# Moving the second half-block's row sums behind two projections, and turning a mask with 80 rows and columns, in a graph attention kernel

## The chip, the cores and the metric

One core of one Trainium2 chip runs the whole kernel. The metric is the device time of one execution in microseconds; lower is better. The kernel before takes 1788.64 us as the median of three runs (1787.53 to 1791.92).

## The reference, cut to what matters

```python
row_zero = exp_v.sum(-1) == 0
q_exp = jnp.where(row_zero[..., None], 0.0, q[:, None, :])
self_feat = jnp.concatenate([exp_v, q_exp], axis=-1) @ W_self.T + b_self
output = self_feat
for d in range(2):
    A = adj_f if d == 0 else jnp.swapaxes(adj_f, 1, 2)
    A = A[:, :, :20, :]                       # 20 key nodes, 11 labels
    cond = A.sum(-1);  vb = A @ w_bias + b_bias
    kv = self_feat[:, :20]
    qh, kh = self_feat @ Wq[d].T + bq[d], kv @ Wk[d].T + bk[d]     # 16 heads of 32
    aff = einsum('bnhd,bmhd->bnhm', qh, kh) / sqrt(32)
    aff = where(cond[:, :, None, :] > 0, aff, NEG) + vb[:, :, None, :]
    out_t = einsum('bnhm,bmf->bnhf', softmax(aff), kv)
    output += einsum('bnhf,hgf->bnhg', out_t, Wout[d]) + bout[d]
return exp_v + relu(output)
```

The input x is 128 batches x 128 nodes x 512 features in f32. For direction 1 the mask is read from the same array with rows and columns exchanged, so a block that arrives as 80 key rows (4 batches x 20 keys) by 128 nodes has to be transposed.

## The kernel before, in words

The kernel runs in three stages, one program for each engine, and each engine works strictly through its own list; semaphores tie the lists together.

Stage 1 (prepare_weights) transposes and folds the weights. At its end VectorE, ScalarE and GpSimd also prepare the key rows of the first two half-blocks: nodes_t (transposed x), nodes_h and nodes_l (its high and low parts). GpSimd makes nodes_l at L320 and counts it in kv_low, which stage 2 calls x_low.

Stage 2 (keys_and_values) works through the 128 batches in eight half-blocks of 16 batches, that is 320 columns (16 batches x 20 keys). For one half-block n there are four features (PE at L978, 12 matmuls each of 128x320, in three passes of high and low parts), one sums matmul (PE at L984, two instructions: the sum of each x row over all features, to find rows of zeros), and sixteen projections, eight for keys and eight for values (L978 again). The features of half-block n+1 are worked in between the projections of half-block n. Who feeds whom:

- add_chunks (GpSimd, L821) adds the four feature chunks of x; sums waits for its counter chunks_added.
- sums is read by nonzero (VectorE, L697), which makes kv_nz. conditions (GpSimd, L797) makes kv_rc from it, and features_out (VectorE, L707) adds kv_rc to a feature in PSUM. ScalarE (L873) takes the high part of the result, and feature_low (GpSimd, L804) the low part, counted in f_low. The projections of a half-block begin with a wait for its four f_low.
- key_out (ScalarE, L889) takes a key out of PSUM and its DMA stores it; by_biases (ScalarE, L902) and by_conditions (GpSimd, L829) multiply it, and constant_sums (VectorE, L726 and L731) sums the products. On VectorE nonzero of the next half-block stands ahead of these sums in the list; on GpSimd two by_conditions stand ahead of conditions.
- Six PSUM banks are used in turn; function free waits for the reader of a bank's earlier contents.

The order on PE is written out in one_half (L1002). Before its loop PE does sums and all four features of half-block 0. In half-block 0 it then does sums and the first feature of half-block 1 before it waits for f_low and does the projections 0, 1, 2, 3. In later half-blocks sums stands after projection 1 and the first feature after projection 2. On GpSimd the list at the start is: add_chunks of half-block 0 (already done at that time), conditions of half-block 0, its four feature_low, and then add_chunks of half-block 1.

Stage 3 (window_loop) goes through 64 pairs of batches, with four pairs in flight. In every second step of the 64 PE runs turn_mask (L1849): it transposes tile m1r, the direction-1 mask of four batches, into PSUM, where ScalarE copies it out (place_masks, L1704). m1r has 128 partitions, of which 80 hold the mask (L1361) and the other 48 are set to zero once by early_clear (GpSimd, L1392). turn_mask stands between the second part of turn_weights (L1832, 128x128 transposes) and the third part of generate (L1772, matmuls on 32 rows of the array).

Of the kernel before, what the change touches and what calls it, by code (L numbers as in the profile page):

```python
# [8 lines left out]
F32 = mybir.dt.float32  # L9
# [4 lines left out]
P = 128  # L14
# [23 lines left out]
def due(count):  # L38

    return not (isinstance(count, int) and count <= 0)  # L40
# [524 lines left out]
def keys_and_values(nc, sb, sem, bank, v):  # L565

    B, F, C, NG, KB, KBLOCKS, HB, MH, HALF, DH, SCALE = (v[n] for n in (
        "B", "F", "C", "NG", "KB", "KBLOCKS", "HB", "MH", "HALF", "DH", "SCALE"))
# [57 lines left out]
    def slot_bank(par, slot):  # L626
        return bank[(SLOTS * par + slot) % RING][:, 0:HALF]

    def x_cols(ap, j, par):
        return ap[:, j, par * HALF:par * HALF + HALF]  # L630

    def halves(eng, body):

        def one_block(blk, last):
            first = isinstance(blk, int) and blk == 0
            body(blk, 2 * blk, 0, first, False, last)
            body(blk, 2 * blk + 1, 1, False, last, last)

        blocks(eng, KBLOCKS, one_block)
# [312 lines left out]
    def tensor_program(pe):  # L952
        def free(n, par, slot, first, last):

            a = SLOTS * par + slot
            while True:
                a -= RING
                ago, s = divmod(a, SLOTS)
                m = n + (ago - par)
                projected = s in PROJ_SLOT  # L960
                if first and ago < par and projected:
                    if a < -SLOTS:
                        return
                    continue
                if last and ago == par and not projected:
                    continue
                break
            if projected:
                pe.wait_ge(kv_out, 2 * NK * m + PROJ_SLOT.index(s) + 1)
            elif s == SUM_SLOT:  # L970
                pe.wait_ge(nz_done, m + 2)
            else:
                pe.wait_ge(feat_out, C * (m + 1) + FEAT_SLOT.index(s) + 1)

        def three(dst, wh, wl, mh, ml):
            for j in range(C):
                for k, (a, b) in enumerate(((wh, mh), (wh, ml), (wl, mh))):
                    mm = nc.tensor.matmul(dst, a(j), b(j), start=(j == 0 and k == 0), stop=(j == C - 1 and k == 2))  # L978
            return mm

        def sums(n, par):

            pe.wait_ge(chunks_added, (C - 1) * (n + 1))
            nc.tensor.matmul(slot_bank(1 - par, SUM_SLOT), ones[:].bitcast(F32), chunk_sum[:],  # L984
                             start=True, stop=True).then_inc(pe_sum, 1)

        def features(n, par, jo):

            if jo == 0:
                pe.wait_ge(x_low, C * n + C)  # L990
            three(slot_bank(1 - par, FEAT_SLOT[jo]),
                  lambda j: ws_h[:, j, jo * P:jo * P + P], lambda j: ws_l[:, j, jo * P:jo * P + P],
                  lambda j: x_cols(xh, j, par), lambda j: x_cols(xl, j, par)).then_inc(pe_feat, 1)

        def projection(n, par, p):

            m, c = p // C, p % C
            three(slot_bank(par, PROJ_SLOT[p]),
                  lambda j: wkv_h[:, m, j, c * P:c * P + P], lambda j: wkv_l[:, m, j, c * P:c * P + P],
                  lambda j: fh[:, par, j, :], lambda j: fl[:, par, j, :]).then_inc(pe_kv, 1)  # L1000

        def one_half(blk, n, par, first, last, tail):  # L1002
            def project(p):
                free(n, par, PROJ_SLOT[p], first, last)
                projection(n, par, p)

            def next_sums():
                if not last:
                    free(n, par, SUM_SLOT, first, last)
                    sums(n + 1, 1 - par)  # L1010

            def next_features(jo):
                if not last:
                    free(n, par, FEAT_SLOT[jo], first, last)
                    features(n + 1, 1 - par, jo)

            if first:
                next_sums()
                next_features(0)
            pe.wait_ge(f_low, C * (n + 1))  # L1020
            project(0)
            project(1)
            if not first:
                next_sums()
            project(2)
            if not first:
                next_features(0)
            project(3)
            next_features(1)
            project(4)  # L1030
            next_features(2)
            project(5)
            next_features(3)
            for p in range(6, 2 * NK):
                project(p)

        pe.wait_ge(v["wkv_low"], 2 * DIRS * C)
        sums(0, 0)
        features(0, 0, 0)
        features(0, 0, 1)  # L1040
        pe.wait_ge(nz_done, 1)
        features(0, 0, 2)
        pe.wait_ge(feat_out, 1)
        features(0, 0, 3)
        halves(pe, one_half)

    return sync_program, vector_program, gpsimd_program, scalar_program, tensor_program


def window_loop(nc, sb, sem, bank, low_banks, v):  # L1050

    B, N, F, C, NG, L, DH, WH, NW = (v[n] for n in ("B", "N", "F", "C", "NG", "L", "DH", "WH", "NW"))
    ws_h, ws_l, a_rows, key_tile = (v[n] for n in ("ws_h", "ws_l", "a_rows", "key_tile"))
    identity, identity_b = v["identity"], v["identity_b"]
# [4 lines left out]
    UN = HU * NG  # L1059
    HM = H * NG  # L1060
    NO = DIRS * C
    EDGE = 4
# [13 lines left out]
    vb = sb("vb", [P, N], F32)  # L1076
    cn = sb("cn", [P, N], F32)
    m0s = sb("m0s", [P, EDGE, NG], F32)
    m1r = sb("m1r", [P, N], F32)
    nzm = sb("nzm", [P, AGES, P], BF16)  # L1080
    sums = sb("sums", [P, 2], F32)
    nzf = sb("nzf", [P, WIN], F32)
# [24 lines left out]
    set_once = sem("set_once")  # L1107
# [17 lines left out]
    pe_m1 = sem("pe_m1")  # L1125
# [19 lines left out]

    OUT, TURN = bank[6], bank[7]
    MASK = low_banks[:, 0, 2 * UN:2 * UN + EDGE * NG]
    MASK_TURN = low_banks[:, 0, 2 * UN:2 * UN + P]
    ROUNDS = ((0, 1, 2), (3, 4, 5), (6, 7))
    NR = len(ROUNDS)  # L1150

# [55 lines left out]
    def gone(t):  # L1207

        if isinstance(t.k, int):
            return sum(len(rounds(Pair(u // 4, u % 4))) for u in range(min(t.n, PAIRS + AGES - 1)))  # L1210
        return NR * t.n - 4
# [102 lines left out]
    def nonzero_rows(dve, p):  # L1314
        dve.wait_ge(summed, 2 * p.n + 2)
        if p.back(4).real():
            dve.wait_ge(c_scaled, 2 * (p.n - 4) + 2)
            dve.wait_ge(pe_e, p.n - 3)
        nc.vector.tensor_scalar(nzf[:, p.ring:p.ring + 2], sums[:], 0.0, None, ALU.not_equal).then_inc(nz_ready, 1)
        spread = nzm[:, p.c % AGES, 0:2 * ZK].rearrange("p (b z) -> p b z", z=ZK)  # L1320
        nc.vector.tensor_scalar(spread[:, :, 2:ZK], sums[:].unsqueeze(2).to_broadcast([P, 2, 2]), 0.0, None,
                                ALU.not_equal).then_inc(nz_ready, 1)

    def shape_of(d):
        return edges[d].shape[0], edges[d].shape[1]
# [17 lines left out]
    def total_and_mask(dve, g, d):  # L1343
        R, X = shape_of(d)
        place = 2 * g + (1 - d if isinstance(g, int) and g == 0 else d) + 1
        dve.wait_ge(weighed, place)
        nc.vector.tensor_reduce(vb[0:R, 0:X], edges[d][:].bitcast(F32), AX.X, ALU.add).then_inc(bias_sum[d], 1)
        nc.vector.tensor_scalar(cn[0:R, 0:X], cn[0:R, 0:X], 0.0, MASKED, ALU.is_le, ALU.mult).then_inc(masked, 1)
        dve.wait_ge(bias_sum[d], g + 1)
        dve.wait_ge(masked, place)  # L1350
        if d == 0:

            if due(g):
                dve.wait_ge(mask_set, 2 * g)
            o = m0s[:].rearrange("p b m -> p (b m)")
        else:

            if due(g):
                dve.wait_ge(pe_m1, g)
            o = m1r[0:EDGE * NG]  # L1360
        nc.vector.scalar_tensor_tensor(out=o, in0=vb[0:R, 0:X], scalar=bb[0:R, :], in1=cn[0:R, 0:X],  # L1361
                                       op0=ALU.add, op1=ALU.add).then_inc(m_done[d], 1)

# [11 lines left out]
        total_and_mask(dve, 0, d)  # L1375

    def early_flags(dve):
        dve.wait_ge(set_once, 4)
        nonzero_rows(dve, Pair(0, 0))

    def row_sums(act, p):
# [7 lines left out]
        row_sums(act, Pair(0, n))  # L1389

    def early_clear(pool):
        pool.memset(m1r[:], 0.0).then_inc(set_once, 1)  # L1392
        pool.memset(nzm[:], 0.0).then_inc(set_once, 1)
        pool.wait_ge(set_once, 2)
        for b in range(2):
            pool.memset(nzm[:, :, ZK * b:ZK * b + 2], 1.0).then_inc(set_once, 1)

# [354 lines left out]
    def tensor_program(pe):  # L1752
# [96 lines left out]
        def turn_mask(t):  # L1849

            pe.wait_ge(gen_taken, gone(t.back(-2)) - 1)
            pe.wait_ge(m_done[1], t.half + 1)
            nc.tensor.transpose(MASK_TURN, m1r[:], identity[:]).then_inc(pe_m1, 1)

        def last_scored(t):

# [92 lines left out]
```

## Time and profile before

| | before |
|---|---|
| median of the runs | 1788.64 us |
| the profiled execution's own time | 1788.13 us |
| its span, first to last instruction | 1786.3 us |
| mean granted TensorE clock | 0.993 |
| PE busy | 1750.2 us (98%) |
| VectorE busy | 1111.3 us (62%) |
| ScalarE busy | 943.8 us (53%) |
| GpSimd busy | 799.2 us (45%) |
| share of PE in the chain that ended last | 95% |

Times in the views count from the start of the span. PE is the matmul row of TensorE, PEld its loading of weights, DVE is VectorE, ACT ScalarE, POOL GpSimd, SP the queue that issues most DMAs. "PEclk" is the granted TensorE clock as a share of its full 2.4 GHz. The chain of waits is followed back from the last instruction; a piece in it is what released the next piece.

### The profile page before, as it was taken

To read this page: it belongs to the slowest core of one execution; us is meant where nothing else is said; L and a number is where in the kernel's file an instruction comes from. 1 tells how busy PE (TensorE), PEld (TensorE's weight loads), DVE (VectorE), ACT (ScalarE), POOL (GpSimd) and SP (SyncE) were. 2 spreads that over 40 slices of the span, in tenths; PEclk is the share of its full clock that TensorE was granted. 3 is DMA by queue.
4 is the path that set the end of the run, shared out by engine and by line. 5 is a ranking of instruction groups with operands and counts; after the bars stand their busy time and mean duration, and the time that the engine had idled before them with its cause. 6 is when DMAs were issued, how large, how long until landed. Compare 5 with 4: busy or idle time off the path is not lost.

```text
span 1786.3 us, 44644 instructions
## 1 busy us (share of the span) xinstructions
PE 1750.2 (98%) x14424; PEld 1586.4 (89%) x14424; DVE 1111.3 (62%) x1811; ACT 943.8 (53%) x1645; POOL 799.2 (45%) x718
## 2 busy tenths in 40 slices
PE   8899999979999999999999999999999999999997
PEld 5799999968889998899888889988899988998896
DVE  2566766766666666666666666666666666666633
ACT  2344444435555555555555555555555555555543
POOL 0455554314444444444444444444444444444444
PEclk9999999989999999999999999999999999999999
DMA  6133333565556474656555555565556456565422
GB/s 202 47 89 90 89 101 104 146 141 143 154 151 187 137 192 135 179 153 174 146 164 155 156 154 156 155 162 155 164 156 177 139 173 175 147 174 155 123 83 94
DMA packets 291516, 258.07 MB, mean 144 GB/s; under 512 B 105968, under 2 KB 221936, under 8 KB 291312
## 3 DMA queue, kind: packets, MB, share of 16 engines
q1 hardware_dynamic: 277920, 244.97, 49.5%
q10 hardware_dynamic: 13392, 10.51, 1.8%
q8 instruction: 112, 1.84, 0.4%
q14 instruction: 92, 0.75, 0.1%
HBM read 199.25 MB, written 56.10 MB: 143 GB/s over the span
## 4 chain that ended last, share of the span: by engine, by line
PE 95%; SPq 1%; DMA 1%; ACT 1%; DVE 1%; issue 1%; POOL 0%; ACTq 0%; DVEq 0%; POOLq 0%
PE bank L1798 31%; PE bank L1817 21%; PE low_banks L978 10%; PE low_banks L1772 10%; PE bank L1840 9%; PE bank L978 5%; PE bank L1832 4%; PE bank L1792 2%; PE bank L488 2%; SPq L672 1%; PE bank L1847 1%; PE low_banks L464 1%; DMA stage<-in_L_cond_Wq 0%; PE bank L504 0%; DMA zc<-z_dram 0%
## 5 line engine op out<-in xcount | busy, mean ns | idle before, releaser
L1798 PE MATMUL bank<-kx,xt_main 128*128 128x160 f32 x4096 | 603.7, 301 | 0.0
L1798 PEld LDWEIGHTS bank<-kx,xt_main 128*128 128x128 f32 x4096 | 579.2, 192 | 3.1
L1696 ACT ACTIVATE wtt<-bank 128x384 f32<-128x384 f32 x252 | 109.2, 433 | 522.5 <-PE bank L1832 522.4
L1637 POOL TENSOR_TENSOR res<-res,xk 128x512 f32<-128x512 f32 x126 | 161.1, 1279 | 416.7 <-ACT res L1676 416.7
L1517 DVE TENSOR_TENSOR sc<-bank,masks 128x320 f32<-128x320 f32 x256 | 125.9, 492 | 323.5 <-PE bank L1798 323.5
L1683 ACT ACTIVATE kx<-low_banks 128x1920 f32<-128x1920 f32 (+1 forms) x193 | 305.2, 1582 | 27.1 <-PE low_banks L1772 27.0
L1619 POOL TENSOR_TENSOR sc<-sc,mx 128x640 f32<-128x640 f32 x128 | 160.3, 1273 | 303.0 <-DVE mx L1529 303.0
L1817 PE MATMUL bank<-ws_h,xh_main 128*128 128x512 f32 x512 | 220.8, 431 | 3.5 <-DVE res L1550 3.5
L1817 PE MATMUL bank<-ws_h,xl_main 128*128 128x512 f32 x512 | 203.5, 397 | 0.0
L1772 PE MATMUL low_banks<-key_tile,a_rows 32*128 32x160 f32 (+3 forms) x4288 | 198.3, 312 | 4.8 <-DMA key_tile<-k_dram 3.0
L1817 PE MATMUL bank<-ws_l,xh_main 128*128 128x512 f32 x512 | 201.7, 394 | 0.0
L1772 PEld LDWEIGHTS low_banks<-key_tile,a_rows 32*128 32x128 f32 x4288 | 152.6, 185 | 37.4 <-issue 37.4
L1613 POOL TENSOR_TENSOR xl_main<-xt_main,xh_main 128x512 fp32r<-128x512 f32 x128 | 164.4, 1284 | 27.5 <-ACT xh_main L1665 27.2
L1840 PE MATMUL bank<-vbd,wtt 128*128 128x128 f32 x1280 | 173.6, 283 | 1.5 <-ACT wtt L1696 1.5
L1628 POOL TENSOR_TENSOR wt<-sc,rs 128x640 f32<-128x640 f32 x128 | 163.3, 1276 | 12.1 <-DVE rs L1536 11.5
L1840 PEld LDWEIGHTS bank<-vbd,wtt 128*128 128x128 f32 x1280 | 153.3, 192 | 12.7 <-issue 12.2
L1550 DVE TENSOR_TENSOR res<-bank,res 128x512 f32<-128x512 f32 x128 | 88.5, 692 | 112.7 <-PE bank L1840 106.6
L1534 DVE TENSOR_REDUCE sm<-sc 128x32 f32<-128x640 f32 x128 | 104.9, 820 | 79.4 <-ACT sc L1688 79.4
L75 DVE STREAM_TRANSPOSE xt_main<-rows_main 128x256 f32<-128x256 f32 x256 | 142.6, 617 | 0.0
L1817 PEld LDWEIGHTS bank<-ws_h,xh_main 128*128 128x128 f32 x512 | 96.3, 188 | 28.8 <-issue 10.3
L1817 PEld LDWEIGHTS bank<-ws_h,xl_main 128*128 128x128 f32 x512 | 96.1, 188 | 23.0
L1832 PE MATMUL bank<-identity,wt 128*128 128x128 f32 x630 | 109.8, 272 | 1.0 <-ACT wtt L1696 1.0
(150 smaller groups left out, 2920.2 us busy)
## 6 DMA issues: line engine op xcount, KB each, us to landing
rows_main<-in_x SPq DMA_DIRECT2D x256, 128.0 KB, 3.8
xs<-in_x SPq DMA_DIRECT2D x64, 512.0 KB, 4.9
xk<-in_x SPq DMA_DIRECT2D x64, 512.0 KB, 4.0
res<-c_dram SPq DMA_DIRECT2D x64, 512.0 KB, 5.7
out<-res SPq DMA_DIRECT2D x128, 256.0 KB, 3.3
adj<-in_mask_BxSxSx_ik SPq DMA_DIRECT2D x32, 440.0 KB, 5.4
adj<-in_mask_BxSxSx_ik SPq DMA_DIRECT2D x128, 110.0 KB
vbd<-v_dram SPq DMA_DIRECT2D x768, 10.0 KB
```

The costliest lines, as they stand in the source:

```text
L75: return eng.transpose(dst, src.rearrange("p t (r j) -> p t r j", j=NQ)[:, :, :, j])
L978: mm = nc.tensor.matmul(dst, a(j), b(j), start=(j == 0 and k == 0), stop=(j == C - 1 and k == 2))
L1613: pool.tensor_tensor(xl[:, :, b, :], xt[:, :, p.ring + b, :], xh[:, :, b, :].bitcast(F32), ALU.subtract).then_inc(x_low, 1)
L1619: pool.tensor_tensor(s, s, mx[:, b, :].unsqueeze(2).to_broadcast([P, DIRS * H, NG]), ALU.subtract).then_inc(s_shifted, 1)
L1628: pool.tensor_tensor(wt[:, b, :].rearrange("p (h m) -> p h m", m=NG), sc[:, p.ring + b, :].rearrange("p (h m) -> p h m", m=NG), rs[:, b, : ...
L1637: pool.tensor_tensor(res[:, p.par, b, :], res[:, p.par, b, :], xk[:, p.par, b, :], ALU.add).then_inc(res_ready, 1)
L1683: nc.scalar.activation(taken(t, g), generated(t, g), ACT.Copy).then_inc(gen_taken, 1)
L1772: mm = nc.tensor.matmul(low_banks[:, r, i * w:i * w + w], a_rows[s, C * d + 2 * hh + c, j, :], key_tile[s, t.par, c, lo * NG:hi * NG], sta ...
L1798: mm = nc.tensor.matmul(dst, xt[:, j, p.ring + b, :], kx[:, t.par, :, 2 * j:2 * j + 2, w * NG:w * NG + NG] .rearrange("p r c m -> p c r m" ...
L1817: mm = nc.tensor.matmul(out_bank(p, b), a, m[:, j, :], start=(j == 0 and k == 0), stop=False)
L1832: mm = nc.tensor.transpose(turn_bank(p, b, part)[:, (c - lo) * P:(c - lo) * P + P], wt[:, b, c * P:c * P + P], identity[:])
L1840: mm = nc.tensor.matmul(out_bank(p, b)[:, 3 * c * DH:(3 * c + SLOTS) * DH], wtt[:, b, c, :], vbd[:, p.par, c, :, b * DH:b * DH + DH], star ...
```

## The change

In half-block 0 the sums of half-block 1 are put after projection 1, where all other half-blocks have them. The first feature of half-block 1 stays ahead of projection 0. The tile m1r gets 80 partitions in place of 128; it is no longer cleared, the counts of set_once fall by one, and turn_mask transposes 80 rows against the 80x80 corner of the identity, into 80 columns of PSUM.

```diff
             if first:
-                next_sums()
                 next_features(0)
             pe.wait_ge(f_low, C * (n + 1))
             project(0)
             project(1)
-            if not first:
-                next_sums()
+            next_sums()
             project(2)
...
-    m1r = sb("m1r", [P, N], F32)
+    m1r = sb("m1r", [EDGE * NG, N], F32)
...
-    MASK_TURN = low_banks[:, 0, 2 * UN:2 * UN + P]
...
-            o = m1r[0:EDGE * NG]
+            o = m1r[:]
...
-        dve.wait_ge(set_once, 4)
+        dve.wait_ge(set_once, 3)
...
-        pool.memset(m1r[:], 0.0).then_inc(set_once, 1)
         pool.memset(nzm[:], 0.0).then_inc(set_once, 1)
-        pool.wait_ge(set_once, 2)
+        pool.wait_ge(set_once, 1)
...
-            nc.tensor.transpose(MASK_TURN, m1r[:], identity[:]).then_inc(pe_m1, 1)
+            nc.tensor.transpose(MASK, m1r[:], identity[0:EDGE * NG, 0:EDGE * NG]).then_inc(pe_m1, 1)
```

## Rows read from the trace of the kernel before

**Rows 1.** Windows: length; busy PE, PEld, DVE, ACT, POOL; PEclk, DMA share, GB/s.

```profile
67.00:75.00 8.00, 7.93 (x54) 7.51 (x52) 3.69 (x10) 1.41 (x3) 5.18 (x7) 1.00 0.01 2
77.24:84.50 7.26, 4.44 (x15) 4.04 (x16) 0.68 (x3) 0.00 (x0) 2.61 (x3) 0.53 0.00 0
...
154.00:330.00 176.00, 176.00 (x1194) 175.21 (x1193) 120.22 (x169) 75.32 (x160) 87.78 (x116) 1.00 0.38 105
345.00:386.00 41.00, 31.20 (x307) 29.91 (x306) 29.96 (x48) 15.47 (x31) 9.62 (x9) 0.86 0.59 134
450.00:1700.00 1250.00, 1250.00 (x10825) 1122.37 (x10823) 799.39 (x1327) 721.66 (x1212) 580.64 (x462) 1.00 0.57 158
```

**Rows 2.** Waits of PE from 74 to 345 us: total, times, longest.

```profile
PE low_banks L984 <- POOL chunk_sum L821: 5.1, 1, 5.1
```

**Rows 3.** Chain of waits, 60 to 200 us: start, length, engine, output, line.

```profile
71.41 1.77 PE bank L978 x12
...
76.34 0.86 POOL kv_fl L804
...
80.06 1.44 PE low_banks L984 x2
81.50 3.14 PE bank L978 x12
...
121.60 0.54 PE bank L984 x2
```

**Rows 4.** Timeline of PE, 66 to 135 us: start, length, instruction.

```profile
74.62 0.31 PE L978 MATMUL low_banks<-nodes_h,ws_l 128*128 128x320 f32 x1
...
84.48 0.31 PE L978 MATMUL low_banks<-kv_fh,wkv_h 128*128 128x320 f32 x1
```

**Rows 5.** Timeline of POOL, 52 to 125 us.

```profile
54.20 3.35 POOL L320 TENSOR_TENSOR nodes_l<-nodes_t,nodes_h 128x320 fp32r<-128x320 f32 x4 [1.89 <-ACT nodes_h L419]
...
78.22 1.79 POOL L821 TENSOR_TENSOR chunk_sum<-chunk_sum,nodes_t 128x320 f32<-128x320 f32 x2
...
89.48 3.08 POOL L797 TENSOR_TENSOR kv_rc<-kv_nz,kv_cbb 128x320 f32<-128x320 bf16 x4
```

**Rows 6.** Timeline of DVE, 66 to 125 us.

```profile
81.54 0.49 DVE L697 TENSOR_SCALAR kv_nz<-low_banks 128x320 bf16<-128x320 f32 x1 [4.11 <-PE low_banks L984]
...
122.17 0.49 DVE L697 TENSOR_SCALAR kv_nz<-bank 128x320 bf16<-128x320 f32 x1 [0.24 <-PE bank L984]
```

**Rows 7.** Windows: a stretch of stage 1 with a pause of PE.

```profile
14.73:20.00 5.27, 4.43 (x6) 2.04 (x7) 0.69 (x1) 0.00 (x0) 0.00 (x0) 1.00 1.02 331
```

**Rows 8.** Chain of waits, 325 to 400 us, where the second stage ends.

```profile
344.87 0.52 ACT kv_kst L889
```

**Rows 9.** Chain of waits, 845 to 935 us: one turn_mask.

```profile
875.06 0.11 PE low_banks L1853
```

**Rows 10.** Timeline of PE around that turn_mask.

```profile
871.44 0.50 PE L1817 MATMUL bank<-ws_h,xh_main 128*128 128x512 f32 x1
871.78 0.39 PE L1817 MATMUL bank<-ws_l,xh_main 128*128 128x512 f32 x1
...
874.68 0.38 PE L1832 MATMUL bank<-identity,wt 128*128 128x128 f32 x2
874.90 0.27 PE L1853 MATMUL low_banks<-identity,m1r 128*128 128x128 f32 x1
```

**Rows 11.** Timeline of the weight loads (PEld) there.

```profile
874.79 0.14 PEld L1853 LDWEIGHTS low_banks<-identity,m1r 128*128 128x128 f32 x1
875.10 0.58 PEld L1772 LDWEIGHTS low_banks<-key_tile,a_rows 32*128 32x128 f32 x16 [0.17 <-issue]
```

**Rows 12.** Instructions of line 1853: duration min/median/max, first and last start.

```profile
L1853 PE MATMUL low_banks<-identity,m1r x32: 272/272/273, 372.1 to 1699.1; 128*128 128x128 f32 x32
```

**Rows 13.** Timeline of POOL, 318 to 336 us.

```profile
324.87 0.20 POOL L1392 MEMSET m1r<- 128x128 f32 x1
...
330.29 0.50 POOL L837 TENSOR_TENSOR kv_zz<-kv_zs,kv_zz 128x160 fp32r<-128x160 f32 x1 [4.54 <-ACT kv_zz L910]
```

## The prediction

> **What bounds the kernel now.** The windows say where PE is short of work [rows 1]. In the third stage it is busy in all of 1250.00 us from 450 to 1700, and in the second stage in all of 176.00 us from 154 to 330: there the time is the sum of what PE streams. From 77.24 to 84.50 it is busy for 4.44 us of 7.26 at a granted clock of 0.53, though the eight microseconds ahead ran at 1.00. The waits of PE from 74 to 345 us name the cause: one wait of 5.1 us, of the sums matmul for chunk_sum on GpSimd, and no other at all [rows 2]. So the reader is to see a single hole at the start of the second stage, and a third stage where a shorter PE instruction is worth its own length.
>
> The chain of waits shows what fills the hole [rows 3]. The last feature of half-block 0 passes PE, DVE and ACT and ends in feature_low on GpSimd, 76.34 to 77.20. Only behind that does GpSimd add chunks for half-block 1, and its last pair of adds ends at 78.22 + 1.79 = 80.01 [rows 5]. PE starts sums at 80.06, and because the clock has fallen (0.53, close to the 1.2 GHz level) sums takes 1.44 us where 0.54 is usual, and the first feature of half-block 1 takes 3.14 us where twelve such matmuls take 1.77 at full clock [rows 3].
>
> **The moved sums.** PE's own pitch is 1.77 / 12 = 0.147 us for one 128x320 matmul. The last matmul of the last feature of half-block 0 starts at 74.62 [rows 4]. In the changed list the next instruction is the first feature of half-block 1. Its x_low was complete at 54.20 + 3.35 = 57.55 [rows 5], and function free asks for no wait there. So it starts at 74.62 + 0.147 = 74.77 at full clock, and its last matmul ends at 74.77 + 11 x 0.147 + 0.31 = 76.70. Then PE waits for the fourth f_low, which comes at 77.20 as before, since nothing on its way is touched. sums began 0.05 us after its releaser; I add that, and 0.11 us because the weights of the first matmul are not loaded ahead (0.50 against 0.39 us for such a matmul in rows 10): 77.36. Before, projection 0 began at 84.48 [rows 4]. That is 7.12 us earlier. The sums now come between projections 1 and 2 and cost 0.54 us there [rows 3], so from projection 2 on PE is 7.12 - 0.54 = 6.58 us earlier.
>
> Is chunks_added ready by then? Projections 0 and 1 take 2 x 1.77, so PE reaches sums at 77.36 + 3.54 = 80.90; the adds end at 80.01. There is no wait, with 0.9 us to spare. Behind sums only the remaining projections are queued on PE; if the adds were late, they would all be late by as much.
>
> Does the clock hold? The pause left is 77.36 - 76.70 = 0.7 us. From 14.73 to 20.00 PE is busy for 4.43 of 5.27 us, a pause of 0.84 us, and the clock is 1.00 [rows 7]. I take full clock.
>
> Who waits for the later sums? nonzero stands first in DVE's list, ahead of the constant sums. It ran at 81.54 [rows 6]; now about 80.90 + 0.54 + 0.1 = 81.5 to 82.0. On GpSimd conditions ran at 89.48, 5.0 us behind projection 0's start [rows 5]; now that is 77.36 + 5.0 = 82.4, when kv_nz is just there. The constant sums of half-block 0 wait for nonzero and are up to 1 us later against PE than they were. That is the order of every later half-block: in half-block 1 sums is at 121.60 and nonzero at 122.17 [rows 3, 6], and with it PE does not pause once from 154 to 330 [rows 1]. I cost it at nothing; without that cover it would cost its 1 us.
>
> Does the shift reach the end? PE leaves the chain at 344.87, where key_out of the last half-block takes over [rows 8]; that work, its stores and the loads behind them start from PE's projections, not from a fixed time. From 345 to 386 PE is busy for 31.20 of 41.00 us [rows 1], so the stretch is set by others, but all of them move with it. I take the whole 6.58 us.
>
> **The mask.** turn_mask runs 32 times [rows 12], and takes 0.11 us of PE's path [rows 9]. Its matmul streams the identity, 128 columns before and 80 after. If the pitch goes with the columns, it becomes 0.11 x 80 / 128 = 0.07, 0.04 us less; the first turn, at 372.1, lies in the stretch that others set, so 31 x 0.04 = 1.2 us. The weight load still has 128 columns, and here it runs ahead, under the transposes before it (its start at 874.79 is 0.11 us ahead of the matmul, rows 10 and 11). No row shows a load of 80 rows, so its price has two ends. Below: if the load sets the pitch, the gain is 0. Above: at 875.10 the next load, of 32 rows, does not run ahead, with 0.17 us idle before it [rows 11]. If the load of 80 rows waited in the same way, it would start at 874.99 (0.20 us behind the transpose that begins at 874.79, as the load at 875.10 is 0.20 us behind 874.90), be exposed for 0.11 us, and generate would come at 874.99 + 0.11 + 0.16 = 875.26 instead of 875.10: 0.16 us later, 32 x 0.16 = 5.1 us lost. I take 1.2 us gained, since the nearest row is line 1853's own: 128 columns of load, a few rows fewer.
>
> The Trainium skill, "TensorE: Matmul & The Clock Gate", Part 3 ("The mechanism"), says that a weight load overlaps matmuls in flight only when its row group differs. By that rule a load on rows 0 to 79, which the matmul before it uses too, would wait. This trace doesn't bear it out for equal rows: the load at 874.79 overlaps a transpose that fills all 128 rows. The rule would make the 5.1 us loss the forecast.
>
> Clearing m1r goes: 0.20 us of GpSimd at 324.87, which then idles 4.54 us before its next step [rows 13]. Worth nothing on the path. The waits on set_once keep their meaning.
>
> **Sum.** 6.58 + 1.2 = 7.8 us, against the profiled execution's 1788.13 (span 1786.3): 1780.3. That execution lies 0.5 us under the median of 1788.64, so I predict 1788.64 - 7.8 = 1780.8.
>
> **Rivals.**
> 1. The shift is swallowed where the second stage ends. For it: PE isn't the bound from 345 to 386 [rows 1]. Against it: the chain enters that stretch from PE's own projections. Only the mask's 1.2 us would be left: 1787.4.
> 2. nonzero, now behind two projections, holds up the constant sums and through them a bank that PE needs in half-block 0. For it: kv_nz comes just when GpSimd wants it. Against it: the steady half-blocks. Price 1 to 4 us: 1781.8 to 1784.8.
> 3. The load of 80 rows isn't run ahead: 6.58 - 5.1 = 1.5 us gained, 1787.1.
> 4. The other side: that load waits for the transposes before it to end altogether, and its own matmul ends before generate starts. The two transposes before it end at 874.68 + 0.38 = 875.06, load 0.14, matmul 0.27 [rows 10, 11]: generate at 875.47 in place of 875.10, 0.37 us later, 32 x 0.37 = 11.8 us. That gives 1788.64 - 6.58 + 11.8 = 1793.9. It decides from 6.58 / 32 = 0.21 us a turn; for it speaks only that 80 rows never occur before, against it that loads of unequal lines run ahead wherever 128 rows follow 128 rows.
>
> **Chances.** Forecast 0.72, with its own range 1779 to 1783; rival 1 0.08; rival 2 0.09; rival 3 0.08; rival 4 0.03. A measurement of this kernel can tell about 0.3%, 5.4 us, from no change, so faster means below 1783.3. Faster: the forecast and a third of rival 2, 0.75. Same: rivals 1 and 3 and the rest of rival 2, 0.22. Slower: rival 4, 0.03. The range is 1778 to 1785.5: it holds the forecast, rival 2 and the spread of single runs, and leaves out rivals 1, 3 and 4.
>
> **What would show it.** Right: line 978 goes on without a gap from 74.77 on, one pause of PE of 0.5 to 0.8 us before 77.4, clock 1.00 from 67 to 84, sums near 80.9 with no wait, projection 0 of half-block 1 about 6.6 us earlier than now, the third stage starting as much earlier, and turn_mask 0.07 us in the chain. Wrong: a wait of sums for chunk_sum, a wait of PE for f_low or a bank later in half-block 0, an idle piece before turn_mask's load, or a longer stretch between PE's last projection and the third stage's steady part.

## The result, and the profile after

The changed kernel takes 1778.52 us (median of 6 runs, 1777.34 to 1781.37) against 1787.71 for the kernel before in the same comparison (6 runs, 1785.11 to 1791.92): a ratio of 0.9952, 95% interval 0.994 to 0.9964, that is 6.4 to 10.7 us faster. A second comparison (experiment 3 below) gave 1781.30 against 1787.15, a ratio of 0.9968, interval 0.9956 to 0.9981, that is 3.4 to 7.9 us. Both intervals hold the 7.8 us that were forecast; the first has its middle near 9, the second near 6.

The profiled execution of the changed kernel took 1779.91 us. Two lines of its page, busy time and its share of the span:

```profile
span 1778.1 us, 44643 instructions
...
PE 1746.2 (98%) x14424; PEld 1584.5 (89%) x14424; DVE 1110.6 (62%) x1811; ACT 943.0 (53%) x1645; POOL 798.6 (45%) x717
```

PE does the same 14424 matmuls, and the span is 8.2 us shorter. The windows after, with the columns of [rows 1]:

```profile
67.00:75.00 8.00, 8.00 (x56) 7.88 (x54) 3.94 (x6) 1.89 (x4) 5.83 (x8) 1.00 0.01 2
75.00:84.00 9.00, 8.39 (x56) 8.08 (x55) 4.55 (x9) 3.63 (x7) 7.94 (x11) 1.00 0.16 56
...
154.00:330.00 176.00, 176.00 (x1196) 175.37 (x1195) 118.78 (x167) 74.57 (x161) 84.31 (x112) 1.00 0.38 105
338.00:379.00 41.00, 31.21 (x303) 29.97 (x302) 29.87 (x49) 15.08 (x30) 9.36 (x8) 0.85 0.60 135
```

The stretch that had PE busy for 4.44 of 7.26 us at a clock of 0.53 [rows 1] is now busy for 8.39 of 9.00 at 1.00. The end of the second stage, shifted by 7 us, looks as before: 31.21 busy of 41.00 at 0.85, against 31.20 at 0.86. All waits of PE from 66 to 345 us, to be read beside [rows 2]:

```profile
PE low_banks L978 <- POOL kv_fl L804: 0.6, 1, 0.6
```

The 5.1 us wait of sums for the adds is gone, and the one wait left is projection 0's, for f_low. The chain of waits, as [rows 3], with the place where PE leaves it, as [rows 8], as the last line:

```profile
69.87 1.77 PE bank L978 x12
...
74.84 0.87 POOL kv_fl L804
...
75.76 3.79 PE low_banks L978 x24
79.55 0.54 PE low_banks L984 x2
...
113.53 0.54 PE bank L984 x2
...
336.72 0.52 ACT kv_kst L889
```

PE takes over straight from feature_low (74.84 + 0.87 = 75.71, PE from 75.76), and sums costs 0.54 us where it now stands. The timelines of PE, POOL and DVE around it:

```profile
74.84 0.31 PE L978 MATMUL bank<-nodes_h,ws_l 128*128 128x320 f32 x1
75.76 0.42 PE L978 MATMUL low_banks<-kv_fh,wkv_h 128*128 128x320 f32 x1 [0.61 <-POOL kv_fl L804]
...
79.39 0.70 PE L984 MATMUL low_banks<-chunk_sum,ones 128*128 128x320 f32 x2
```

```profile
76.73 1.83 POOL L821 TENSOR_TENSOR chunk_sum<-chunk_sum,nodes_t 128x320 f32<-128x320 f32 x2
...
80.88 3.09 POOL L797 TENSOR_TENSOR kv_rc<-kv_nz,kv_cbb 128x320 f32<-128x320 bf16 x4
```

```profile
80.12 0.49 DVE L697 TENSOR_SCALAR kv_nz<-low_banks 128x320 bf16<-128x320 f32 x1 [4.19 <-PE low_banks L984]
80.53 0.83 DVE L726 STREAM_TRANSPOSE kv_pt<-kv_prod 128x640 f32<-128x640 f32 x1
```

In this execution the whole second stage begins 1.54 us earlier than in the one before (the last feature of half-block 0 is at 69.87 in place of 71.41), although nothing in stage 1 was changed. So the reader should not compare times from the span's start, but times from PE's first feature. The table does so for every profile taken. "Second stage" is from the start of the first feature's first matmul to the start of the last projection's last matmul, "hand-over" from there to the third turn of the mask, "third stage" from there to the last turn; "turn to turn" is the length of an undisturbed period of two steps.

| kernel | first feature | second stage | hand-over | third stage | turn to turn |
|---|---|---|---|---|---|
| before | 67.49 | 292.86 | 80.8 | 1258.0 | 43.380 |
| changed | 65.95 | 286.33 | 80.8 | 1257.9 | 43.367 |
| 1, sums alone | 65.58 | 286.33 | 81.7 | 1258.6 | 43.380 |
| 2, mask alone | 68.18 | 293.04 | 84.3 | 1258.7 | 43.367 |
| 3, changed again | 67.66 | 286.43 | 79.0 | 1258.3 | 43.367 |
| 4, early adds | 66.52 | 285.78 | 82.6 | 1257.7 | 43.367 |
| 5, steady order | 67.17 | 289.69 | 84.1 | 1258.4 | 43.367 |
| 6, filled hole | 67.14 | 291.41 | 82.7 | 1259.7 | 43.380 |
| 7, mask 96 | 67.62 | 286.40 | 84.6 | 1258.8 | 43.380 |

The second stage repeats within 0.1 to 0.2 us from one profile to the next. The first feature's start (65.6 to 68.2), the hand-over (79.0 to 84.6) and the third stage (1257.7 to 1259.7) differ by microseconds and do not go with the change. Differences of that size are enough for the two comparisons above to lie 3 us apart, and they are why the second stage's column, not the total, is what tells the theories apart.

The mask turn after: all instructions of its line, and then PE and PEld around one turn, to be read beside [rows 10, 11, 12].

```profile
L1849 PE MATMUL low_banks<-identity,m1r x32: 233/233/235, 363.9 to 1690.9; 80*128 80x80 f32 x32
```

```profile
866.48 0.38 PE L1828 MATMUL bank<-identity,wt 128*128 128x128 f32 x2
866.70 0.23 PE L1849 MATMUL low_banks<-identity,m1r 80*128 80x80 f32 x1
...
1300.36 0.23 PE L1849 MATMUL low_banks<-identity,m1r 80*128 80x80 f32 x1
```

```profile
866.59 0.14 PEld L1849 LDWEIGHTS low_banks<-identity,m1r 80*128 80x128 f32 x1
866.86 0.45 PEld L1768 LDWEIGHTS low_banks<-key_tile,a_rows 32*128 32x128 f32 x12
```

The matmul lasts 233 in place of 272 ns, and the load of generate begins 0.16 us behind it in place of 0.20: the 0.04 us are there. The load of 80 rows runs ahead, 0.11 us before its matmul, as the one of 128 rows did. But ten periods, 866.70 to 1300.36, are 43.366 us each, and in the kernel before the turn at 874.90 [rows 10] is followed ten periods later by

```profile
1308.70 0.27 PE L1853 MATMUL low_banks<-identity,m1r 128*128 128x128 f32 x1
```

which is 43.380 each. Only 0.0133 of the 0.040 us reaches the period.

### The profile page after: what moved, and what is told of

It reads as the page before. It is cut to its first block, busy times and chain, and to the rows that moved or that the text cites. A ratio compares the mean times of both kernels' runs of the same rounds, so it can differ in the third digit from the quotient of the medians.

```text
span 1778.1 us, 44643 instructions
## 1 busy us (share of the span) xinstructions
PE 1746.2 (98%) x14424; PEld 1584.5 (89%) x14424; DVE 1110.6 (62%) x1811; ACT 943.0 (53%) x1645; POOL 798.6 (45%) x717
## 4 chain that ended last, share of the span: by engine, by line
PE 91%; issue 3%; DMA 1%; DVE 1%; POOL 1%; SPq 1%; ACT 1%; ACTq 0%; POOLq 0%; DVEq 0%
PE bank L1794 31%; PE bank L1813 21%; PE low_banks L1768 10%; PE bank L1836 9%; PE low_banks L978 7%; PE bank L1828 4%; PE bank L978 3%; PE bank L1788 2%; PE bank L488 2%; POOL kv_prod L829 1%; SPq L672 1%; PE bank L1843 1%; PE low_banks L464 1%; DMA stage<-in_L_cond_Wq 0%; DMA zc<-z_dram 0%
## 5 line engine op out<-in xcount | busy, mean ns | idle before, releaser
L978 PE MATMUL low_banks<-kv_fh,wkv_h 128*128 128x320 f32 x352 | 110.6, 314 | 0.6 <-POOL kv_fl L804 0.6
```

## The experiments

### 1 to 3: the two parts apart, and the change again

Kernel 1 is the kernel before with the move of sums alone, kernel 2 with the mask alone, kernel 3 the changed kernel; all in one comparison.

```diff
# kernel 1
             if first:
-                next_sums()
                 next_features(0)
...
-            if not first:
-                next_sums()
+            next_sums()
# kernel 2 (the clearing and its counts go as in the change)
+    m1r = sb("m1r", [EDGE * NG, N], F32)
...
+            nc.tensor.transpose(MASK, m1r[:], identity[0:EDGE * NG, 0:EDGE * NG]).then_inc(pe_m1, 1)
```

> The sums of half-block 1 are moved, the mask is turned with 128 rows and columns as before. Theory A (the hole at the start of the second stage is worth what the trace shows, and the mask only what it takes off the period of two steps): the first sums behind projection 1 of half-block 0, sums of half-block 1 to sums of half-block 0's features about 6.5 us earlier relative to PE's first feature than before; turn to turn of the mask stays 43.380 us; time 6 to 7 us below before. Theory B (the mask carries what the measured 9.2 us has above 6.6): the same 6.5 us in the trace, and a time that is about 2.5 us above the changed kernel. Theory C (the move alone gives all of it, through something behind the second stage): time about 9 us below before, and the third stage begins more than 6.6 us earlier.

> The mask is turned with 80 rows and columns, the sums stay where they were. Theory A: turn to turn 43.367 us in place of 43.380, 0.0135 x 31 = 0.4 us in all; time 0 to 1 us below before. Theory B: time about 2.5 us below before. Theory C: no difference in time.

> The changed kernel once more on the same chip as the other three. All theories: 7 to 9 us below before. Theory A: the two parts add up, so that this is within 1 us of the run with the sums alone; the start of PE's first feature differs between profiles by a microsecond or two without any change in its code, as stage 1 waits for its first loads. Theory B: 2 to 3 us below the run with the sums alone.

Measured, against 1787.15 us for the kernel before (26 runs): sums alone 1780.79 (11 runs), ratio 0.9973, interval 0.9961 to 0.9985; mask alone 1787.81 (12 runs), ratio 1.0005, interval 0.9994 to 1.0016; both 1781.30 (9 runs), ratio 0.9968, interval 0.9956 to 0.9981. In the traces the second stage is 292.86 - 286.33 = 6.53 us shorter with the sums alone, as in the changed kernel, and not shorter with the mask alone; the period is 43.380 and 43.367. Theory A stands. Theory B, the mask as carrier of the rest, falls: kernel 2 is not 2.5 us faster, and kernel 3 not faster than kernel 1. The 0.4 us that theory A gives the mask lie inside kernel 2's interval, so only its trace shows them. Theory C falls too: kernel 1's interval is 2.7 to 7.0 us and leaves out 9 us, and its hand-over of 81.7 us is no shorter than before. Both comparisons' intervals (6.4 to 10.7 and 3.4 to 7.9 us) hold the 6.5 + 0.4 us that the traces show; what the 9.2 us of the first have above that is not told from the spread of runs.

### 4: the adds earlier on GpSimd, the sums where they were

If the hole came from the place of the adds in GpSimd's list, it can be closed from that side as well. This kernel has the mask of 80 rows, puts sums back ahead of the first feature, gives the chunk sums two tiles, and adds the chunks of half-block 1 ahead of conditions.

```diff
-            chunk_sum = sb("chunk_sum", [P, HALF], F32)
+            chunk_sum = sb("chunk_sum", [P, 2, HALF], F32)
...
         add_chunks(0, 0)
+        add_chunks(1, 1)
         conditions(0)
         for j in range(C):
             feature_low(0, 0, j)
-        add_chunks(1, 1)
...
             if first:
+                next_sums()
                 next_features(0)
```

> The mask of 80 rows, and the sums of half-block 1 back ahead of its first feature and of projection 0, where they were before; but the chunk sums lie in two tiles, and GpSimd adds the chunks of half-block 1 ahead of conditions of half-block 0, in time in which it was idle, so that they are long done. Theory A (it was the place of the adds on GpSimd, not the place of sums on PE): no wait of PE for chunk_sum; the pause of 0.6 us before projection 0 is filled by sums (0.54), and everything behind is 0.5 us earlier than in the changed kernel; time within 1 us of the changed kernel. Rival (sums ahead of the projections costs by itself, through nonzero or a bank): a wait of PE elsewhere in half-block 0, or a time nearer to before.

Measured: 1779.89 us (5 runs), ratio 0.9955, interval 0.9938 to 0.9972. The second stage takes 285.78 us, 0.55 less than in the changed kernel, and the waits of PE from 66 to 345 us have no line left. POOL and PE in its timelines, and its window:

```profile
59.25 0.87 POOL L821 TENSOR_TENSOR chunk_sum<-nodes_t 128x320 f32<-128x320 f32 x1
60.20 1.80 POOL L821 TENSOR_TENSOR chunk_sum<-chunk_sum,nodes_t 128x320 f32<-128x320 f32 x2
67.66 3.10 POOL L797 TENSOR_TENSOR kv_rc<-kv_nz,kv_cbb 128x320 f32<-128x320 bf16 x4 [5.66 <-DVE kv_cbb L688]
```

```profile
73.80 0.70 PE L984 MATMUL low_banks<-chunk_sum,ones 128*128 128x320 f32 x2
...
76.33 0.41 PE L978 MATMUL low_banks<-kv_fh,wkv_h 128*128 128x320 f32 x1
```

```profile
67.00:84.00 17.00, 16.92 (x114) 16.50 (x113) 9.52 (x16) 5.50 (x11) 10.53 (x14) 1.00 0.09 30
```

The adds end at 62.00, and sums follows the last feature without a pause. So sums ahead of the projections cost nothing by itself; what cost was the wait. In the trace this is the shortest second stage of all the kernels; the run's time (interval 0.9938 to 0.9972 against 0.9956 to 0.9981 for kernel 3 in the same comparison) does not tell the 0.55 us from the changed kernel.

### 5 and 6: the cover, and the clock

The change leaves the first feature of half-block 1 ahead of the wait for f_low. Kernel 5 takes it away and gives half-block 0 the order of all others. Kernel 6 is the kernel before with eight matmuls, whose result nobody reads, in the hole.

```diff
# kernel 5
-            if first:
-                next_features(0)
             pe.wait_ge(f_low, C * (n + 1))
...
             project(2)
-            if not first:
-                next_features(0)
+            next_features(0)
# kernel 6
             if first:
+                for _ in range(8):
+                    nc.tensor.matmul(bank[6][:, 0:HALF], ones[:].bitcast(F32), x_cols(xt, 0, 1), start=True, stop=True)
                 next_sums()
```

> Half-block 0 in the order of all others: the first feature of half-block 1 too stands behind projection 2, so that PE has nothing between its last feature of half-block 0 and the wait for f_low. Theory A (a pause of PE costs its length, and the first feature ahead of projection 0 is cover of 1.76 us for the wait for f_low): one wait of PE for f_low of 0.6 + 1.76 = 2.4 us, and from the first feature's start to the last projection's start 286.33 + 1.76 = 288.1 us if the clock stays at 1.00, up to 2 us more if it falls in the pause; time about 2 us above the changed kernel. Rival (the projections catch up later, since GpSimd and ScalarE pace half-block 0): 286.3 us again.

> The kernel before, with eight extra matmuls of 128x320 (16 instructions, result read by nobody) on PE ahead of its wait for the adds. Theory A (the hole costs its 5.1 us and 2 us more through the clock that falls in it): PE works on until about 79.1, the clock stays at 1.00, sums still begins at about 80.1, but sums and the first feature take 0.54 and 1.77 us in place of 1.44 and 3.14; from the first feature's start to the last projection's start 292.9 - 2.2 = 290.7 us. Rival (the slower matmuls behind the hole have nothing to do with the pause): 292.9 us.

Kernel 5 took 1782.78 us against 1787.75 before (ratio 0.9973, interval 0.9953 to 0.9994). Its second stage is 289.69 us, 3.36 more than in the changed kernel, and not the 1.76 of the feature alone. Its one wait, the matmuls behind it, and two windows show why:

```profile
PE low_banks L978 <- POOL kv_fl L804: 2.3, 1, 2.3
```

```profile
76.94 0.55 PE L978 MATMUL low_banks<-kv_fh,wkv_h 128*128 128x320 f32 x1 [2.32 <-POOL kv_fl L804]
77.28 0.47 PE L978 MATMUL low_banks<-kv_fl,wkv_h 128*128 128x320 f32 x1
77.55 0.47 PE L978 MATMUL low_banks<-kv_fh,wkv_l 128*128 128x320 f32 x1
...
82.09 0.70 PE L984 MATMUL low_banks<-chunk_sum,ones 128*128 128x320 f32 x2
```

```profile
77.00:80.00 3.00, 3.00 (x12) 3.00 (x13) 0.11 (x2) 0.00 (x0) 2.55 (x3) 0.51 0.00 0
80.00:84.00 4.00, 4.00 (x26) 3.84 (x26) 1.17 (x2) 2.18 (x4) 1.83 (x3) 0.94 0.20 67
```

The pause is 2.32 us, 1.7 more than in the changed kernel, and behind it twelve matmuls go at a clock of 0.51, one every 0.27 us in place of 0.147. From the start of projection 0 to sums PE takes 5.15 us (76.94 to 82.09) in place of 3.63 in the changed kernel (75.76 to 79.39): 1.5 us more. The two make up 3.2 of the 3.36 us. Behind the pause of 0.61 us of the changed kernel the clock stayed at 1.00. The rival (that half-block 0 is paced by others and catches up) falls.

Kernel 6 took 1787.14 us (ratio 0.9991, interval 0.9971 to 1.0011). The filled hole in PE's timeline, and the windows:

```profile
74.42 4.47 PE L1019 MATMUL bank<-nodes_t,ones 128*128 128x320 f32 x16
79.73 0.81 PE L984 MATMUL low_banks<-chunk_sum,ones 128*128 128x320 f32 x2 [0.83 <-POOL chunk_sum L821]
...
337.47 0.42 PE L978 MATMUL bank<-kv_fh,wkv_h 128*128 128x320 f32 x1 [0.28 <-ACT kv_kst L889]
```

```profile
77.00:80.00 3.00, 2.17 (x9) 1.26 (x8) 0.09 (x2) 0.00 (x0) 2.52 (x3) 1.00 0.00 0
80.00:84.00 4.00, 4.00 (x27) 3.84 (x27) 0.49 (x1) 0.00 (x0) 0.00 (x0) 1.00 0.00 0
```

The clock stays at 1.00. Projection 0 starts 14.99 us behind the first feature in place of 16.99. In the changed kernel it is 9.81, 7.18 us earlier than before: 2.0 us of these were the clock, not the wait. PE keeps the 2.0 us, projection by projection, up to the last half-block. There it waits at 337.47 for ScalarE's key_out, which it did not before, and from the matmul behind that on it is 1.45 us ahead (291.41 at the end of the stage). So the 2.2 us that were expected were 0.2 too many at projection 0, and a wait far behind it took the rest.

### 7 to 11: where two thirds of the mask's 0.04 us went

Kernels 7 and 9 turn 96 and 112 rows and columns, kernel 10 only the first 64 of the 80 rows, and kernels 8 and 11 turn the 80 rows twice and three times. In kernels 7 and 9 m1r has as many partitions as are turned, and is cleared once as in the kernel before; rows and columns change together in all of them. Each was run once, at 1777.77 to 1786.46 us, and single runs do not tell hundredths of a microsecond in a period; the periods in their traces do.

```diff
# kernels 7 and 9 (96, 112)
-            nc.tensor.transpose(MASK, m1r[:], identity[0:EDGE * NG, 0:EDGE * NG]).then_inc(pe_m1, 1)
+            nc.tensor.transpose(low_banks[:, 0, 2 * UN:2 * UN + 96], m1r[:], identity[0:96, 0:96]).then_inc(pe_m1, 1)
# kernel 10
+            nc.tensor.transpose(low_banks[:, 0, 2 * UN:2 * UN + 64], m1r[0:64], identity[0:64, 0:64]).then_inc(pe_m1, 1)
# kernel 8 (twice; kernel 11 three times)
+            nc.tensor.transpose(MASK, m1r[:], identity[0:EDGE * NG, 0:EDGE * NG])
             nc.tensor.transpose(MASK, m1r[:], identity[0:EDGE * NG, 0:EDGE * NG]).then_inc(pe_m1, 1)
```

> The changed kernel with the mask turned with 96 rows and columns (the last 16 rows zero, cleared once). By columns alone the turn would take 0.11 x 96 / 128 = 0.083 us, and turn to turn would be 43.380 - 0.027 = 43.353. Theory A (two thirds of what the turn saves comes back later in the period, as with 80: 0.0135 of 0.040 kept): 43.371. Rival (it is a load of less than 128 rows that costs 0.027 us, whatever the columns): 43.380. Theory D (the period goes in steps of some other clock, not with the turn's length): 43.367 or 43.380.

> The changed kernel with the turn of the mask done twice in a row. If the period goes with what PE streams: 43.367 + 0.07 = 43.437. Theory A (a third of a change comes through): 43.367 + 0.023 = 43.390. Theory D (steps): anything between, the same in every period.

> The changed kernel with the mask turned with 112 rows and columns (rows 80 to 111 zero). By the columns alone the turn is 0.0133 us shorter than with 128. Theory R (a load of fewer than 128 rows costs 0.027 us, columns save their share): turn to turn 43.380 - 0.0133 + 0.027 = 43.393. Theory S (the matmul is shorter by its columns, but the rest of the period goes in steps of 0.0067 us or more and gives back what does not fill a step): 43.373 or 43.380, never above 43.380.

> The changed kernel, but only the first 64 of the 80 mask rows are turned; the mask of the fourth batch's last keys is left out. By the columns alone the turn is 0.0533 us shorter than with 128. Theory R: 43.380 - 0.0533 + 0.027 = 43.353. Theory S: a multiple of 0.0067 us between 43.327 and 43.367.

> The changed kernel with the turn of the mask done three times in a row. Done twice, the period rose from 43.367 to 43.413, 0.0467 for a turn that streams 0.067. Theory R gives the third turn its full 0.067: 43.480. Theory S: 43.447 to 43.480, in steps of 0.0067.

| rows and columns | matmul, ns | turn to turn, us | against 128 | columns alone |
|---|---|---|---|---|
| 128 | 272 | 43.380 | | |
| 112 | 260 | 43.393 | +0.013 | -0.013 |
| 96 | 247 | 43.380 | 0.000 | -0.027 |
| 80 | 233 | 43.367 | -0.013 | -0.040 |
| 64 | 271 | 43.493 | +0.113 | -0.053 |
| 80, twice | 231 and 235 | 43.413 | +0.033 | +0.027 |
| 80, three times | 230 to 234 | 43.482 and 43.512 by turns | +0.117 | +0.093 |

From 80 to 112 theory R is met to a thousandth: the columns save their share, and 0.027 us come back whatever their number. It was made from 80 and 96, so that 112 is its test. Theory A of experiment 7 (two thirds of any saving come back) and theory S (steps, never above 43.380) both fall with 43.393 at 112. Theory R fails at 64, where it gave 43.353. PEld and PE of kernel 10 show what is new there:

```profile
870.36 0.13 PEld L1849 LDWEIGHTS low_banks<-identity,m1r 64*128 64x128 f32 x1 [0.17 <-issue]
```

```profile
870.05 0.38 PE L1828 MATMUL bank<-identity,wt 128*128 128x128 f32 x2
870.36 0.27 PE L1849 MATMUL low_banks<-identity,m1r 64*128 64x64 f32 x1
...
1305.29 0.27 PE L1849 MATMUL low_banks<-identity,m1r 64*128 64x64 f32 x1
```

The load of 64 rows does not run ahead: 0.17 us idle before it, as before the loads of 32 rows [rows 11], and it starts together with its matmul. Ten periods, 870.36 to 1305.29, are 43.493 each: 0.14 us more than columns and the 0.027 give. This is the third rival of the prediction, at 64 rows; at 80 it does not happen. Two turns were expected at 43.437 if all that PE streams came through, and three at 43.480 by theory R; they came at 43.413 and, on the mean, 43.497. Both are off by 0.02, which is nearly the 0.027 in question, so they do not support theory R.

Where do the 0.027 us come back? Not at the turn. Worked out from the starts of the same matmuls in the traces, a kernel leads the one before by this much (us) within one period:

| place in the period | 80 | 96 | 112 | 80, twice |
|---|---|---|---|---|
| behind the turn, at generate | 0.039 | 0.026 | 0.012 | -0.032 |
| 7.3 us later | 0.034 | 0.021 | 0.007 | -0.034 |
| 24.1 us later | 0.013 | 0.000 | -0.013 | -0.033 |
| 42.5 us later | 0.001 | -0.012 | -0.026 | -0.033 |
| at the next turn | 0.013 | 0.000 | -0.013 | -0.033 |

With 80, 96 and 112 rows the lead is lost in the same steps at the same places. The steps, 0.006 to 0.015 us each, lie at the matmuls of self_features (128x512) and of scores (128x160), whose lengths change by up to 0.007 us. The kernel that turns 80 rows twice loses nothing behind generate: its period is 0.033 longer, close to the 0.027 of the columns alone. So the 0.027 us are not a price that each load of fewer than 128 rows pays, as theory R has it. What makes those matmuls longer with one turn of 80 to 112 rows, and not with two, is not settled.

## Why the prediction was right, and where it was not

- **The hole and its end.** PE goes on at full clock, pauses once (0.61 us; 0.7 was expected), and projection 0 follows, 7.18 us earlier than before (7.12 expected). 6.58 us were expected from projection 2 on; the second stage is 6.53 us shorter, and 6.53 again with the sums alone. Shown by experiment 1.
- **What the 6.5 us are made of.** Experiments 5 and 6 split it: 2.0 us of it were the fallen clock, and the feature that stays ahead of the wait is worth 3.4 us, of which the clock is some 1.5. The prediction's sum holds both, but did not price them apart.
- **The clock: a true value from a misread row.** The prediction took full clock behind a short pause from [rows 7], where the window says 1.00. The matmuls in it say otherwise:

```profile
15.57 3.75 PE L488 MATMUL bank<-w_low,wqt 128*128 128x512 f32 x4 [0.88 <-DVE wqt L326]
...
21.07 1.88 PE L488 MATMUL bank<-w_low,wqt 128*128 128x512 f32 x4
```

  The four behind the pause took twice as long as four of the same form 5.5 us later (and than the same four in the changed kernel's profile, 1.95 us), so PE ran at half its speed there, the 1.2 GHz level, and these rows do not show a clock that holds. That it held behind the 0.61 us was luck as far as this step goes; kernel 6, behind its wait of 0.83 us, is what shows it.
- **sums and its followers.** Shifted by 1.54 us for the earlier start, sums came at 80.93 (80.9 expected), kv_nz at 81.66, conditions at 82.42 (82.4 expected). No bank and no later f_low made PE wait. The second rival is excluded by the waits.
- **The hand-over.** The shift reached the end, and the first rival falls: the sums alone are 2.7 to 7.0 us faster. That the hand-over has 80.8 us in both of the first two profiles is chance. It is 79.0 to 84.1 among the changed kernel and kernels 3, 4 and 5, whose third stage has the same code. The prediction did not name this spread; the 1778 at the lower end of its range was only just below the measured 1778.52.
- **The mask: the step that was mis-sized.** The term was "31 x 0.04 = 1.2 us". The 0.04 us are there at the turn, and the load of 80 rows runs ahead as assumed; but the period is 0.0133 us shorter, 31 x 0.0133 = 0.4 us. What failed is the premise that in the third stage "a shorter PE instruction is worth its own length": this one was worth a third of it. The mechanism of the third rival is real, but sets in between 80 and 64 rows; the fourth, full serialising, was not seen at any of the heights that were turned.
- **The rule weighed against the trace.** The Trainium skill, "TensorE: Matmul & The Clock Gate", Part 3 ("The mechanism"), says that a weight load overlaps matmuls in flight only when its row group differs; the same section also has a load pulled ahead when it goes to the background weight buffer. The load at 866.59 overlaps a transpose on all 128 rows, rows 0 to 79 among them, so this trace does not agree with the first; whether the second is what lets the load through, no run here shows. The load of 64 rows, in kernel 10, does wait.
- **The total.** 7.8 us were forecast. The traces give 6.5 + 0.4 = 6.9; the comparisons gave 9.2 and 5.9. That 7.8 lies between those two is the spread of runs, and speaks neither for nor against the mask's 1.2 us.

## What to carry to other kernels

A hole of PE is priced with the matmuls behind it: read the granted clock of the next windows, hold it against the lengths of the matmuls there, and ask which piece of ready work can stand in the hole, since a pause shortened from 2.3 to 0.6 us was worth 3.4. When a matmul waits for a slow helper, moving the matmul back and moving the helper forward are two cures, and the second can be the better one where the helper's engine was idle. Judge a change of a few microseconds by the stretch that it touches, measured from an event just ahead of it, and not by the span.

## What was not expected of the hardware

- A pause of 2.32 us of PE (kernel 5) was followed by twelve matmuls at a granted clock of 0.51; pauses of 0.61 us (the changed kernel) and of 0.83 us (kernel 6) were not followed by a fall.
- A weight load of 64 rows did not run ahead under 128-row matmuls, and cost 0.14 us more, while loads of 80, 96 and 112 rows began 0.11 us ahead of their own matmuls.
- One turn of 80, 96 or 112 rows and columns gave back 0.027 us of what it saved in a period of 43.38 us, in the same small steps far from the turn; two turns of 80 gave back nothing there.
